# The first six and last batches of a 32-batch pipeline in a hand-written order, identity products in TensorE's gaps, and the epsilons on GpSimd

**Trace summary.** One profiled execution on the slowest core, in us unless ns is written; L12 is line 12 of the kernel. 1 busy time (PEld: TensorE's weight loads), 2 busy tenths in 40 slices (PEclk: granted clock), 3 DMA queues, 4 the chain that ended last, 5 costly groups with the idle time before them and its releaser, 6 DMA issues.

```text
span 707.1 us, 19858 instructions
## 1 busy us (share of the span) xinstructions
PE 648.1 (92%) x6272; PEld 423.4 (60%) x6272; DVE 590.4 (84%) x1822; ACT 554.8 (78%) x1153; POOL 502.3 (71%) x718
## 2 busy tenths in 40 slices
PE   5667889999999999999999999999999999999865
PEld 3443445666666666666666666666666666665554
DVE  5537799999999999999999999999999999888432
ACT  1154789889889888888889889888888888887721
POOL 4685576888877777778778877777778788632322
PEclk9996899999999999999999999999999999999998
DMA  4021222333333332322333333333323333331121
GB/s 108 8 54 45 54 55 56 84 92 88 88 86 82 85 83 77 91 77 78 93 92 93 80 86 81 85 84 78 93 72 83 92 93 81 81 84 48 41 75 47
DMA packets 98345, 53.95 MB, mean 76 GB/s; under 512 B 13760, under 2 KB 98240, under 8 KB 98240
## 3 DMA queue, kind: packets, MB, share of 16 engines
q1 hardware_dynamic: 98240, 52.67, 28.6%
HBM read 22.49 MB, written 4.46 MB: 38 GB/s over the span
## 4 chain that ended last, share of the span: by engine, by line
PE 47%; DVE 20%; POOL 16%; issue 11%; DMA 2%; ACT 2%; SPq 1%; POOLq 0%; DVEq 0%; ACTq 0%
DVE neg_max L990 11%; PE bank_o L1423 11%; PE bank_m L1367 7%; PE bank_s L1384 5%; PE bank_d L1585 5%; POOL rest L606 4%; PE bank_a L1495 4%; PE bank_a L1516 4%; POOL rstd L495 3%; POOL x L576 3%; POOL aw L564 3%; DVE stats L971 3%; PE bank_c L1458 3%; DVE ve L1095 2%; PE bank_d L1563 2%
## 5 line engine op out<-in xcount | busy, mean ns | idle before, releaser
L990 DVE TENSOR_REDUCE neg_max<-bank_m 128x4 f32<-128x1024 f32 x256 | 310.0, 1211 | 35.5 <-PE bank_m L1367 31.7
L693 ACT ACTIVATE probs<-bank_s 128x1024 f32<-128x1024 f32 x256 | 262.1, 1024 | 44.3 <-PE bank_s L1384 44.1
L1423 PE MATMUL bank_o<-probs,v_one 128*32 128x256 f32 x2048 | 137.9, 387 | 0.2
L1367 PE MATMUL bank_m<-k_stack,q_stack 62*128 62x256 bf16 x1024 | 101.2, 276 | 13.7 <-DVE neg_max L990 13.7
L657 POOL TENSOR_TENSOR hidw<-hid,mix_wide 128x512 f32<-128x512 f32 x64 | 79.9, 1268 | 34.8 <-DMA mix_wide<-mix_dram 34.8
L1384 PE MATMUL bank_s<-q_stack,k_stack 64*128 64x256 bf16 x1024 | 100.0, 273 | 4.2 <-ACT probs L693 4.1
L1423 PEld LDWEIGHTS bank_o<-probs,v_one 128*32 128x32 f32 x2048 | 53.8, 109 | 46.8 <-issue 21.2
L635 POOL TENSOR_TENSOR rstd<-ve,minus_half 128x2 f32<-128x2 f32 x32 | 22.8, 711 | 79.8 <-DVE ve L982 79.8
L1585 PE MATMUL bank_d<-w,hidw 128*128 128x128 f32 x512 | 72.1, 288 | 5.9 <-POOL hidw L657 3.6
L1585 PEld LDWEIGHTS bank_d<-w,hidw 128*128 128x128 f32 x512 | 68.2, 203 | 8.9 <-POOL hidw L657 3.8
L1563 PE MATMUL bank_d<-n4T,w_1s 128*128 128x256 f32 x256 | 69.7, 395 | 2.3 <-ACT hid L835 1.6
(11 more groups left out here) (126 smaller groups left out, 1324.9 us busy)
## 6 DMA issues: line engine op xcount, KB each, us to landing
mix_wide<-mix_dram SPq DMA_DIRECT2D x64, 256.0 KB, 3.9
q_stack<-parts SPq DMA_DIRECT2D x192, 64.0 KB, 2.1
k_stack<-parts SPq DMA_DIRECT2D x192, 64.0 KB, 2.1
xin<-in_L_attn_x_dram SPq DMA_DIRECT2D x32, 128.0 KB, 2.1
out_dram<-ob SPq DMA_DIRECT2D x32, 128.0 KB, 2.1
q_stack<-max_hi SPq DMA_DIRECT2D x64, 4.0 KB
q_stack<-max_lo SPq DMA_DIRECT2D x64, 4.0 KB
w<-in_L_ffn_W_dram SPq DMA_DIRECT2D x2, 256.0 KB, 3.2
```

Source lines behind the costliest of these rows:

```text
L693: eng.activation(probs[:, 2 * j % P_RING:2 * j % P_RING + 2, :, :].rearrange("p e t n -> p (e t n)"), bank_s[:, :], ACT.Exp).then_inc(p_ok ...
L990: eng.tensor_reduce(neg_max[:, b.turnof(2), j // 4, :, j % 4, :], bank_m[:, :].rearrange("p (g t n) -> p g t n", g=2, t=TT), AX_X, ALU.max ...
L1367: ins = eng.matmul(bank_m[:, (TT * g + t) * N:(TT * g + t + 1) * N], q_stack[k][rows, j, t * P:(t + 1) * P], k_stack[k][rows, j, :], start ...
L1423: ins = eng.matmul(bank_o[32 * j:32 * (j + 1), u * N:(u + 1) * N], v_one[:, k, t, PAIRS * rows + PAIR_ORDER[at], :], probs[:, (2 * at + ro ...
```

**Old kernel.**

| what | before |
|---|---|
| median of 3 runs | 711.02 us |
| the profiled execution's own time | 708.9 us |
| its span in the trace | 707.1 us |
| TensorE (PE) busy | 648.1 us, 92% |
| VectorE (DVE) busy | 590.4 us, 84% |
| ScalarE (ACT) busy | 554.8 us, 78% |
| GpSimd (POOL) busy | 502.3 us, 71% |
| mean granted clock of TensorE | 0.978 |

**Reference program.**

```python
x = L0_attn_x                                    # (32, 256, 128) float32
x = x + _L0_attn_ref(_layernorm(x), ...)
x = x + _L0_ffn_ref(_layernorm(x), ...)

# _L0_attn_ref; its recurrence starts at zero and each new state is a product with the old, so inv is zero
x_inner = x @ W_in + b_in
y = inv @ W_sp + b_sp                            # = b_sp
g = jax.nn.silu(x_inner @ W_g + b_g)
out = y * g @ W_out + b_out
out = _ln(x + out, norm_w, norm_b)

# _L0_ffn_ref, dk = 8
xn = layer_norm(x, g1, b1)
q, k, v = (xn @ Wq, xn @ Wk, xn @ Wv)            # split in 16 heads
attn = jax.nn.softmax(q k^T / sqrt(dk))
x = x + (attn v) @ Wo
xn2 = layer_norm(x, g2, b2)
topv, topi = jax.lax.top_k(xn2 @ Wg, 2)
probs = jax.nn.softmax(topv)
h = relu(xn2 @ W1[e]);  y = h @ W2[e]            # 8 experts, 64 hidden each
return x + (y weighed by the two probs)
```

**Change tried.** Each engine's program is written out by hand for the first six and the last batches (functions head and tail), and only slots 2 to 28 use the common order. That common order is another one on every engine. The epsilon of all four norms moves from VectorE to GpSimd. The values that fill k_stack are set by GpSimd, and those of q_stack are set in between other steps of VectorE. v_one is cleared before GpSimd's first sigmoid and no longer after it. In TensorE's head 129 products of the identity with itself (keep_warm) stand between the steps; they write to a part of bank_s that nobody reads. In the tail the routing of batches 30 and 31 stands ahead of the expert products of batches 30 and 31. The arithmetic of the results is the same. The diff is cut: the heads and tails are shown in parts, the one of TensorE most fully.

```diff
-        FIRST, LAST = -6, B + 6
+
...
             def slot(at):
-                shift(at(0), 0)
-                mix_down(at(-3))
-                mix_up(at(-3))
+                stack_high(at(2))
+                store(at(-4))
                 shift(at(0), 1)
-                next_x(at(5))
-                store(at(-4))
-                stack_high(at(2))
+                stack_low(at(2))
                 stack_mid(at(2))
-                stack_low(at(2))
+                shift(at(1), 0)
+                next_x(at(6))
+                mix_down(at(-2))
+                mix_up(at(-2))
+
...
+            def set_keys(k):
+                eng.memset(k_stack[k][:, :, :].bitcast(F32), TWO_ONES).then_inc(s_set, 1)
+
             def wide(v):
                 return v[:, :].rearrange("p (o d) -> p o d", o=1).broadcast_to([P, TT, D])
+
+            def epsilon_first(b):
+                if not b:
+                    return
+                eng.wait_ge(mv1_ok.sem, mv1_ok.at(b))
+                if b.past(1):
+                    eng.wait_ge(rstd1_ok.sem, rstd1_ok.at(b.ago(1)))
+                eng.tensor_scalar(ve1[:, :], mv1[:, :, 1], EPS, None, ALU.add).then_inc(ve1_ok.sem, 1)
 
             def rstd_first(b):
                 if not b:
...
+            def epsilon_third(b):
+                if not b:
+                    return
+                k = b.turnof(2)
+                eng.wait_ge(mv3_ok.sem, mv3_ok.at(b))
+                if b.past(1):
+                    eng.wait_ge(rstd3_ok.sem, rstd3_ok.at(b.ago(1)))
+                eng.tensor_scalar(ve3[:, 0, :], mv3[:, k, :, 1], EPS, None, ALU.add).then_inc(ve3_ok.sem, 1)
+                eng.tensor_scalar(ve3[:, 1, :], mv3[:, k, :, 1], 1.0 + EPS, EPS * EPS, ALU.mult, ALU.add)\
+                   .then_inc(ve3_ok.sem, 1)
+
             def rstd_third(b):
                 if not b:
                     return
...
+            def head():
+                epsilon_first(Batch(0))
+                set_keys(0)
+                rstd_first(Batch(0))
+                shift_first(Batch(0))
+                set_keys(1)
+                set_keys(2)
+                set_keys(3)
+                places()
+                L_biased(Batch(0))
+                sigmoid(Batch(0), 0)
+                sigmoid(Batch(0), 1)
+                x_biased(Batch(0))
+                x_biased(Batch(1))
+                epsilon_first(Batch(1))
+                epsilon_second(Batch(0))
+                rstd_second(Batch(0))
+                rstd_first(Batch(1))
...
             def slot(at):
-                part_low(at(1))
                 sigmoid(at(3), 0)
                 sigmoid(at(3), 1)
+                epsilon_third(at(2))
                 rstd_third(at(2))
                 shift_third(at(2))
                 mixed(at(-4), 0)
                 mixed(at(-4), 1)
+                epsilon_fourth(at(-2))
+                residual(at(1))
+                epsilon_second(at(3))
                 rstd_fourth(at(-2))
-                residual(at(1))
                 rstd_second(at(3))
                 normed(at(3))
+                epsilon_first(at(4))
                 rstd_first(at(4))
+                without_high(at(2))
                 shift_first(at(4))
                 both_sums(at(-2))
-                without_high(at(2))
                 weighed(at(3))
                 x_biased(at(4))
                 first_sum(at(3))
                 L_biased(at(4))
-
+                part_low(at(2))
+
...
             def slot(at):
+                hidden(at(-3), 2)
+                nT_copy(at(2))
+                mix_copy(at(-3))
+                exponential(at(-1), 6)
+                biased_qk(at(2))
+                exponential(at(-1), 7)
+                part_high(at(2))
+                values(at(2))
                 exponential(at(0), 0)
                 weighed_copy(at(-1), 1)
                 max_high(at(0), 1)
@@ -874,27 +1190,100 @@
                 LT_copy(at(4))
                 part_mid(at(2))
                 hidden(at(-2), 0)
+                keep(at(2))
                 onT_copy(at(-1))
                 tangents(at(4))
                 exponential(at(0), 3)
                 scaled_third(at(2))
+                exponential(at(0), 4)
                 gap_power(at(-2))
-                exponential(at(0), 4)
                 centred_third(at(3))
                 exponential(at(0), 5)
+                weighed_copy(at(0), 0)
                 max_high(at(1), 0)
-                weighed_copy(at(0), 0)
-                hidden(at(-2), 2)
-                nT_copy(at(3))
-                keep(at(2))
-                mix_copy(at(-2))
-                exponential(at(0), 6)
-                biased_qk(at(3))
-                exponential(at(0), 7)
-                part_high(at(3))
-                values(at(3))
-
+
...
-            def fold_mix():
+            def fold_z():
                 eng.wait_ge(s_fold_p, 2)
                 folded(eng.tensor_copy(w_z[:, :], bank_d[:, 0:DIN]))
-                for k in range(4):
-                    eng.memset(k_stack[k][:, :, :].bitcast(F32), TWO_ONES).then_inc(s_set, 1)
+
+            def set_queries(k):
+                eng.memset(q_stack[k][:, :, :].bitcast(U32), 0).then_inc(s_set, 1)
+
+            def fold_mix():
                 eng.wait_ge(s_load_mix, 16 * MIX_LOADS)
                 eng.wait_ge(s_fold_p, 3)
                 folded(eng.tensor_tensor(b_z[:, :], bank_c[:, 0:FB], b_g_c[:, :], ALU.add))
...
-            def epsilon_first(b):
-                if not b:
-                    return
-                epsilon(ve1, mv1, ve1_ok, mv1_ok, rstd1_ok, b)
-                if b.n == 0:
-                    fold_mix()
-                if b.n == 1:
-                    fold_columns()
-
             def gated(b, f):
                 if not b:
...
+            def head():
+                set_queries(0)
+                stats_first(Batch(0))
+                set_queries(1)
+                moments_first(Batch(0), 0)
+                set_queries(2)
+                set_queries(3)
+                moments_first(Batch(0), 1)
+                fold_turned()
+                fold_z()
+                fold_mix()
+                gated(Batch(0), 0)
+                gated(Batch(0), 1)
+                stats_first(Batch(1))
+                moments_first(Batch(1), 0)
+                mixing_sum(Batch(0))
+                moments_first(Batch(1), 1)
+                stats_second(Batch(0))
+                moments_second(Batch(0), 0)
+                moments_second(Batch(0), 1)
+                fold_gains()
+                stats_third(Batch(0))
...
+                maxima(at(0), 6)
+                stats_first(at(4))
+                moments_first(at(4), 0)
+                moments_first(at(4), 1)
+                maxima(at(0), 7)
+                result(at(-4))
+                centred_fourth(at(-2))
                 maxima(at(1), 0)
                 max_low(at(0), 1)
                 maxima(at(1), 1)
@@ -1273,65 +1741,187 @@
                 maxima(at(1), 2)
                 stats_third(at(3))
                 tops(at(-2))
+                tops_at(at(-2), 0)
                 moments_third(at(3), 0)
+                tops_at(at(-2), 1)
                 moments_third(at(3), 1)
-                tops_at(at(-2), 0)
-                epsilon_third(at(3))
                 maxima(at(1), 3)
+                gated(at(4), 0)
                 gaps(at(-2))
-                gated(at(4), 0)
                 gated(at(4), 1)
-                tops_at(at(-2), 1)
                 maxima(at(1), 4)
                 second_sum(at(-1))
+                stats_fourth(at(-1))
                 mixing_sum(at(4))
                 maxima(at(1), 5)
                 tops_float(at(-2))
                 denominator(at(-2))
-                stats_fourth(at(-1))
+                moments_fourth(at(-1), 0)
                 first_share(at(-2))
                 picks(at(-2))
                 second_share(at(-2))
-                moments_fourth(at(-1), 0)
+                max_low(at(1), 0)
                 picks_weighed(at(-2))
                 moments_fourth(at(-1), 1)
                 mix_sum(at(-2))
-                epsilon_fourth(at(-1))
                 stats_second(at(4))
-                max_low(at(1), 0)
                 moments_second(at(4), 0)
                 moments_second(at(4), 1)
-                maxima(at(1), 6)
-                epsilon_second(at(4))
-                centred_fourth(at(-1))
-                maxima(at(1), 7)
-                stats_first(at(5))
-                moments_first(at(5), 0)
-                moments_first(at(5), 1)
-                result(at(-3))
-                epsilon_first(at(5))
-
+
...
+            def keep_warm(times):
+                for _ in range(times):
+                    eng.matmul(bank_s[:, 512:512 + P], ident[:, :], ident[:, :], start=True, stop=True)
+
+            def fold_turn():
+                eng.wait_ge(s_load_z, 16 * Z_LOADS)
                 for j in range(FB):
```

(309 more changed lines are left out.)

554 lines of the change are left out of this document (511 added, 43 removed).

**Effect.** Faster: a run takes 3.3% less time than it did.

The changed kernel takes 687.01 us (median of 4 runs, 685.14 to 688.93), the kernel before beside it 710.7 us (709.17 to 711.87). The ratio is 0.9668, with a 95% interval of 0.9634 to 0.9702: faster by 23.7 us. The profiled execution took 685.14 us.

What follows compares the result with a forecast made beforehand. TensorE was taken to bound the steady slots, with head and tail outside them on the path. 711 - 16 (head) - 7 (tail) = 688, plus 1 us allowed for delaying identity products: 689 us, range 679 to 702.

Steps and rivals of the forecast that it cites:

- 16 us in the head: Before the first product with the probabilities: faster TensorE, earlier clearing of v_one and interleaved GpSimd operations save about 16 us.
- 7 us in the tail: At the end: batch 31's routing ahead of the last three expert products overlaps its DRAM wait with batch 30's, about 7 us.
- nothing in the slots: Steady slots: epsilons move to GpSimd, which has room; reordered scores and weighing neutral within 0.1 us a slot, 3 us either way.
- 1 us lost: Allowance of 1 us for identity products that arrive at the slow clock and delay real work.
- 12 from a fast TensorE: Head: identity products bring the full clock early, so slow groups on the chain give back some 12 us.
- 3 from clearing v_one earlier: Head: v_one's clearing, 3.46 us of GpSimd on the chain, moves into a wait before the first sigmoid, about 3 us.
- 1 from interleaving: Head: interleaving GpSimd's first operations saves perhaps 1 us more.
- ten groups at 1.2 us: Head chain: about ten gate_inner, inner_out, queries and keys groups, each giving back about 1.2 us at full clock.
- 10.75 us between two transfers: Tail: batch 31's weights begin their DRAM broadcast 10.75 us after batch 30's; overlapping the waits was to give about 7 us.
- The other side: Head and slots: clock never lifted, identity products delay the head, 27 slots cost 0.5 us each; about 716 us, slower 0.04.
- price of 0.4 us for an identity product: Head, in the slower case: 129 identity products at roughly 0.4 us, twice what they should take, push the chain back.

**Why the prediction was right in its time and wrong in its parts.**

The forecast was 689 us, from 16 us in the head, 7 us in the tail, nothing in the slots and 1 us lost; 687.01 us was measured. That the total came near is luck: a missed gain of 9.0 us in the slots made up for a head and a tail that gave less than forecast.

Two causes of about the same size made the kernel faster. In the head, 10.9 us came from identity products that keep TensorE at full speed within the written order; leaving them out cost 8.5 us by the medians, and 9.7 us of the 10.9 by the traces. In the full slots, 9.0 us came from two small instructions a batch, the third norm's epsilon, that left VectorE; moving nothing else in the old kernel gave 10.3 us. The tail gave 4.2 us in the trace.

**The cause in the slots was missed.** The forecast read TensorE as the bound of the full slots (580 of 596 us busy) and took the epsilons' move and the new order as neutral within 0.1 us a slot. The slots fell from 19.32 to 18.97 us, 9.0 us over 25 batches. With nothing changed in the old kernel but the third norm's epsilon moved from VectorE to GpSimd it took 699.71 us, ratio 0.9841 (0.9822 to 0.9861): 10.3 us by one change. The failed step is the reading of an engine that is 97% busy as one that cannot gain: in 380 us of full slots TensorE waited 20 times, 4.9 us in all, for a row maximum, and VectorE's row maximum stood behind this pair. These waits are 0.25 us of the 0.35 us a slot; the other 0.1 us shows as no wait and stays open. The pair took 0.92 + 0.46 us where the other epsilons of the same shape take 0.16 us, because it began while GpSimd was in an instruction and ended with it: in 31 of 32 batches the first of the pair ended 0.02 to 0.03 us behind GpSimd's 1.16 us instruction, however late it had begun. The Trainium skill has a rule for this: "SBUF — State Buffer", section "SBUF: two separate sides", calls the pair of ports that VectorE (in its modes that use both of its ports) and GpSimd share an exclusive lock, held for the whole instruction by whoever starts first. By that rule the trace agrees: the end times coincide. The new order of steps within the slot had no visible part: all new slots without written head and tail took 702.68 us, the moved epsilons with the old order 700.46 us.

**Head: right cause, size too large.** Forecast 16 us: 12 from a fast TensorE, 3 from clearing v_one earlier, 1 from interleaving. Measured up to batch 0's mixing weights: 10.9 us. That TensorE was slow was read rightly: inner_out took 2.09 us in the old head and 1.10 to 1.17 us in the new one, half speed (1.2 GHz) against full (2.4 GHz). Leaving the identity products out cost 8.5 us (695.47 us), not 12, though by the traces batch 0 came 9.7 us later. The mis-sized term is the count and the gain of each: the forecast had ten groups at 1.2 us, but the chain before holds eight of them up to the first product with the probabilities, of 1.92 to 2.09 us, and in the changed kernel all but one of such groups take 1.06 to 1.17 us, so each gives back about 0.95 us and eight some 7.6 us. The Trainium skill, "TensorE: Matmul & The Clock Gate", Part 1, says that a clock gate lowers the array to 1.2 GHz by how busy it has been; the trace agrees, as the same eight passes halve when the gaps ahead of them are filled. The 3 us for v_one did not show as such: the new order without identity products brought batch 0 forward by only 1.2 us, and the clearing stayed on the chain, at 12.06 us. What the forecast also lacked is that the two need each other: the identity products in the old order took 709.57 us, ratio 0.9986 (0.9971 to 1.0), and brought batch 0 forward by 2.4 us.

**Tail: right direction, size too large.** Forecast 7 us, from the last batch's round trip through DRAM running beside batch 30's. With the common order in the tail's place the kernel took 691.82 us, 4.8 us more than with the written tail; between the two main kernels the traces have 4.2 us from batch 25 to 31. Batch 30's round trip did leave the chain that ends last, but little time came of it: batches 30 and 31 turn their weights 9.5 us apart instead of 10.8 us, and the mean granted clock there was 1.00 instead of 0.84, which may explain these 1.3 us as well. The term that failed is the 10.75 us between two transfers, taken as time of which overlap gives back 7: in place of batch 30's trip stand expert products of batch 29 and the gate and hidden products of batch 31, which have to be done before its weights exist. The last round trip did not become cheaper: from the turning of its weights to the end it is 14.1 us before and 14.5 us after. What the tail gained for certain came from the batches before, which drew together at full granted clock: from batch 25 to 30 it took 79.5 us before and 76.6 us after (16.9 to 15.6 us and 15.4 to 13.5 us for two pairs of them).

**The other side**, identity products that never lift TensorE's speed and a slot that gets 0.5 us longer, did not occur: the products lifted the speed, and the slot got shorter. Its price of 0.4 us for an identity product was too high: on the chains they take 0.12 us each at full speed and 0.23 us at half speed. Its sum of 716 us is off too: 711 us and 27 slots of 0.5 us less the tail's 7 us is 717.5 us before any delay in the head.

**What to carry to other kernels.**

In a kernel whose main engine is 97% busy, look at what the remaining waits hang on: here a short VectorE instruction that began while GpSimd worked on SBUF lasted until GpSimd's instruction ended, a step that TensorE waits for stood behind it, and moving it away paid in every slot. Compare an instruction's mean with others of its shape; 0.92 us against 0.16 us is such a sign. Filling TensorE's gaps was worth 8.5 us in a head written for it; in the old order, where real steps waited behind the filling, the kernel took 709.57 us against 710.03 us, so try it together with the order, not alone.

**What the runs showed that was not expected.**

- A granted clock of 1.00 in a view can be a missing entry. For the kernel before, the views give 1.00 up to 50 us, while inner_out takes 2.09 us instead of 0.89 us; but its trace has no entry for the clock before 52.0 us. In the kernel with only the third epsilon moved, whose head is otherwise the same, the entries begin at 27.9 us, and the same stretch reads 0.53:

```profile
30.00:50.00 20.00, 12.48 (x40) 8.92 (x41) 5.80 (x29) 7.92 (x20) 15.68 (x27) 0.53 0.18 48
```

  Where entries are missing, the durations of equal products tell TensorE's speed.
- When the third epsilon left VectorE, its delay passed to another instruction: the cast to top_atf went from 0.156 to 0.636 us on average, and no cost in time shows.
- VectorE's busy time in a fixed window hid what was gained: 350.73 and 350.04 us in the same 380 us. Those hold 19.7 slots before and 20.0 slots with the third epsilon moved, so it fell by 0.35 us a slot, from 17.83 to 17.48 us.
- The last two batches were 9.5 to 13.9 us apart in the eight traces, by and large the further the lower the granted clock there (1.00 to 0.50), also between kernels with the same tail.
